# Graph attention layer on 8 cores: projected values kept in the own masks' tile, chunk work beside the projections

**Trace summary.** One profiled execution on the slowest core, in us unless ns is written; L12 is line 12 of the kernel. 1 busy time (PEld: TensorE's weight loads), 2 busy tenths in 40 slices (PEclk: granted clock), 3 DMA queues, 4 the chain that ended last, 5 costly groups with the idle time before them and its releaser, 6 DMA issues.

```text
span 455.7 us, 10558 instructions; the slowest of 8 cores (453.1 to 455.7 us)
## 1 busy us (share of the span) xinstructions
PE 432.6 (95%) x4083; PEld 378.2 (83%) x4083; DVE 405.5 (89%) x953; ACT 357.1 (78%) x704; POOL 75.0 (16%) x131
## 2 busy tenths in 40 slices
PE   8788999778999999999999999999999999999986
PEld 8677988567888888888888888888888888988774
DVE  2798859899999999999999999999999994858985
ACT  1244789999998999889889898989899853648692
POOL 1136400023325221223010101011010000000000
DMA  7828400355867697767765655555646210830001
GB/s 214 247 61 113 68 2 2 46 78 76 117 112 105 105 145 132 102 109 108 116 101 89 106 94 106 90 107 79 119 72 122 37 47 25 234 91 1 2 1 37
DMA packets 38530, 41.24 MB, mean 90 GB/s; under 512 B 5680, under 2 KB 29392, under 8 KB 38480
## 3 DMA queue, kind: packets, MB, share of 16 engines
q0 software_dynamic: 16432, 24.93, 38.3%
q1 hardware_dynamic: 21280, 14.69, 11.6%
q10 hardware_dynamic: 768, 0.95, 0.7%
HBM read 61.65 MB, written 3.83 MB: 144 GB/s over the span
## 4 chain that ended last, share of the span: by engine, by line
PE 77%; DVE 10%; ACT 7%; DMA 3%; issue 1%; SPq 0%; DVEq 0%; ACTq 0%
PE acc L1275 30%; PE acc L1287 30%; PE acc L235 6%; DMA work<-in_x 3%; PE acc L1405 2%; ACT work L435 1%; ACT yv L561 1%; ACT work L555 1%; DVE work L804 1%; DVE yv L791 1%; PE turn L1178 1%; DVE stats L712 1%; PE acc L1353 1%; PE acc L1352 1%; PE acc L1348 1%
## 5 line engine op out<-in xcount | busy, mean ns | idle before, releaser
L1287 PE MATMUL acc<-yv,work 128*128 128x257 f16 x1352 | 169.3, 273 | 7.9 <-DVE work L750 6.2
L1275 PE MATMUL acc<-yv,work 128*128 128x258 f16 x1352 | 169.7, 273 | 0.0
L1287 PEld LDWEIGHTS acc<-yv,work 128*128 128x128 f16 x1352 | 130.5, 97 | 27.5 <-DVE work L750 7.6
L1275 PEld LDWEIGHTS acc<-yv,work 128*128 128x128 f16 x1352 | 130.8, 97 | 18.3
L435 ACT ACTIVATE work<-work,bcol 128x256 f32<-128x256 f32 x338 | 142.0, 502 | 5.1 <-DVE work L750 5.1
L804 DVE SCALAR_TENSOR_TENSOR work<-work 128x256 f32<-128x256 f32 (+3 forms) x181 | 116.4, 646 | 1.6 <-ACT work L435 1.6
L750 DVE SCALAR_TENSOR_TENSOR work<-work 128x1280 f16<-128x1280 f16 (+1 forms) x65 | 100.1, 1542 | 3.0 <-ACT work L476 3.0
L476 ACT ACTIVATE work<-work 128x1280 f16<-128x1280 f32 (+1 forms) x65 | 84.9, 1307 | 7.3 <-DVE work L804 6.9
L341 POOL DMA_DIRECT2D work<-in_strips x65 | 35.4, 545 | 244.7 <-PE acc L1287 220.8
L235 PE MATMUL acc<-whi,ht 128*128 128x256 f16 (+2 forms) x224 | 39.8, 274 | 6.3 <-DVE ht L738 4.6
L235 PE MATMUL acc<-wlo,ht 128*128 128x256 f16 (+2 forms) x112 | 30.6, 274 | 0.0
(11 more groups left out here) (168 smaller groups left out, 544.9 us busy)
## 6 DMA issues: line engine op xcount, KB each, us to landing
work<-in_strips POOLq DMA_DIRECT2D x52, 320.0 KB, 5.0
work<-in_strips POOLq DMA_DIRECT2D x13, 384.0 KB, 5.5
xin<-in_x SPq DMA_DIRECT2D x13, 256.0 KB, 3.0
work<-h_rows SPq DMA_DIRECT2D x2, 1536.0 KB, 12.6
work<-in_x SPq DMA_DIRECT2D x3, 768.0 KB, 15.1
mask<-in_strips POOLq DMA_DIRECT2D x13, 128.0 KB, 5.6
h_rows<-hparts SPq DMA_DIRECT2D x13, 128.0 KB, 1.8
mask<-in_strips POOLq DMA_DIRECT2D x13, 80.0 KB, 5.7
```

The costliest lines, as they stand in the source:

```text
L1275: nc.tensor.matmul(bank_a(i)[:, 0:D + 2], a_ring[:, k % AR, j - a, c], yv[:, j, (Y_HI, Y_LO)[q], :], start=(j == 0 and q == 0), stop=(j == ...
L1287: mm = nc.tensor.matmul(bank_w(i)[:, 0:D + 1], x_ring[:, k % XR, q, j - a, c], yv[:, j, (V_HI, V_CROSS)[q], 0:D + 1], start=(j == 0 and q ...
```

**Starting point.**

| what | value |
|---|---|
| time, median of 3 | 458.21 us (458.16 to 458.72) |
| the profiled execution's own time | 457.53 us |
| its span on the slowest core | 455.7 us |
| TensorE matmul busy | 432.6 us, 95% |
| VectorE busy | 405.5 us, 89% |
| ScalarE busy | 357.1 us, 78% |

**Computes.**

```python
def _L0_gnn_ref(x, adj_a, adj_b, W_sa, a_sa, W_gcnb, b_gcnb, Wa, ba, Wb, bb):
    type_sum_a = adj_a @ x
    type_sum_b = adj_b @ x
    attn_a = sigmoid(concatenate([type_sum_a, x], axis=1) @ Wa.T + ba)
    attn_b = sigmoid(concatenate([type_sum_b, x], axis=1) @ Wb.T + bb)
    h = x @ W_sa                                   # "values"
    s_left, s_right = h @ a_sa[0, :Hd], h @ a_sa[0, Hd:]
    scores = s_left[:, None] + s_right[None, :]
    e = where(adj_a != 0, exp(-leaky_relu(scores, 0.01)), 0.0)
    attn = e / (sum(e, axis=1, keepdims=True) + 1e-05)
    x_a = attn @ h                                 # "attended sum"
    x_b = adj_b @ (x @ W_gcnb) + b_gcnb            # "near sum"
    return sigmoid(attn_a * x_a + attn_b * x_b)

h = maximum(_layernorm(x), 0.0)
x = x + _L0_gnn_ref(h, adj, adj, ...)
h = maximum(_layernorm(x), 0.0)
x = x + _L1_gnn_ref(h, adj, ...)                   # dense masked attention, own rows only
```

**Modification.** Three things. The 32-bit values (and the input rows) go from the rings into the tile of the own masks, which is loaded much later, except for the last six tiles, which lie in the last slot of the halves' ring; the raw weights go from the exponentials' ring to the first slots of the halves' ring. The exponentials of chunks 0, 1 and 2 are all issued between the projection pairs 4 to 12 (before: chunks 0 and 1, pairs 9 to 12), with the bounds of chunks 0 and 1 and the high and low half of chunk 0. After the projections the value tiles are split chunk by chunk between the steps of chunks 1 to 4 (before: all 26 at once), and TensorE does all five near sums of tile 0 of strip 1 before its first attended sum.

```diff
-    X_PARTS = [(0, 4), (4, 10), (10, 16), (16, 22), (22, 26)]
+    X_PARTS = [(0, 4), (4, 10), (10, 16), (16, 20), (20, 26)]
+    LOW_ROWS = 20
...
-        xall = region(w0 + v_at, T * D, F32).rearrange("p (t d) -> p t d", t=T)
-        wall = region(w0, KC * WCOLS, F32).rearrange("p (k c) -> p k c", k=KC)
...
+        x_low = mask1[:, :, :].rearrange("p t i -> p (t i)").bitcast(F32)[:, 0:LOW_ROWS * D].rearrange("p (t d) -> p t d", d=D)
+        x_high = region(x0 + (XR - 1) * X_BYTES, (T - LOW_ROWS) * D, F32).rearrange("p (t d) -> p t d", d=D)
+        def xall(a, z):
+            return x_low[:, a:z] if z <= LOW_ROWS else x_high[:, a - LOW_ROWS:z - LOW_ROWS]
+        wall = region(x0, KC * WCOLS, F32).rearrange("p (k c) -> p k c", k=KC)
...
-        SOON = CHUNKS[1][1] + 1
-        SOON_COLS = 8
-        EXP_AT = {9: (0, 0, 3), 10: (0, 3, 6), 11: (1, 6, 9), 12: (1, 9, 11)}
+        SOON = {4: (0, 6), 9: (6, 16)}
+        SLB0_AT = min(SOON)
+        EXP_AT = {4: (0, 0, 2), 5: (0, 2, 3), 6: (0, 3, 4), 7: (0, 4, 6), 9: (1, 6, 9), 10: (1, 9, 11), 11: (2, 11, 14), 12: (2, 14, 16)}
+        BOUND_AT, HIGH_AT, LOW_AT = {8: 0, 11: 1}, {8: 0}, {9: 0}
...
 ScalarE, in the loop over the pairs p:
                     expo(*EXP_AT[p])
+                if p in HIGH_AT:
+                    split_high(HIGH_AT[p])
+            split_high(1)
...
 ScalarE, after the projections:
+            act.wait_ge(bcol_ok, 3)
+            values_high(0)
+            values_high(1)
+            expo(3)
+            values_high(2)
+            split_high(2)
+            values_high(3)
+            expo(4)
+            values_high(4)
+            act.wait_ge(g_mm, 1)
+            nc.scalar.activation(g_hl[:, 0], acc[2][:, :].rearrange("p (m d) -> p m d", m=KC), ACT.Copy, scale=G_SCALE).then_inc(g_hi, 1)
+            split_high(3)
+            split_high(4)
+            spread(0)
...
 VectorE, in the loop over the pairs p:
-                if p == SOON_COLS - 1:
-                    columns_soon(0, SOON)
+                if p + 1 in SOON:
+                    a, z = SOON[p + 1]
+                    columns_soon(a, z)
+                    v.tensor_scalar(bcol[:, a:z], smt[:, a:z, 4], -0.99, LN_K, ALU.mult, ALU.add).then_inc(bcol_ok, 1)
...
-                if p == PAIRS - 2:
-                    bound(0, None)
+                if p in BOUND_AT:
+                    bound(BOUND_AT[p], None)
+                if p in LOW_AT:
+                    split_low(LOW_AT[p])
...
-            bound(1, None)
+            bound(2, None)
...
 VectorE, after the projections:
+            split_low(1)
+            values_low(0)
+            values_low(1)
+            bound(3, None)
+            values_low(2)
+            split_low(2)
+            values_low(3)
+            bound(4, None)
+            values_low(4)
...
+            split_low(3)
+            split_low(4)
+            gate_columns()
...
 TensorE:
-                if p == SOON_COLS:
+                if p == SLB0_AT:
                     pe.wait_ge(sm_ok, 1)
...
-                if k % CPS == 0 or k == NK - 2:
+                if k == CPS:
+                    for k2 in range(CPS, 2 * CPS):
+                        near(k2, 0)
+                    attended(k, 0)
+                    attended(k + 1, 0)
+                elif CPS + 1 < k < 2 * CPS:
+                    attended(k, 0)
+                elif k % CPS == 0 or k == NK - 2:
                     products(k, 0)
                     products(k + 1, 0)
```

More of the change, by code:

```diff
@@ L135, in build @@
         x_ring = region(x0, 2 * XR * CJ * SW, F16).rearrange("p (r q j i) -> p r q j i", r=XR, q=2, i=SW)
-        avec = region(w0 + (KC * WCOLS + 2 * D) * 4, 2 * D, F32)
-        v_at = WR * W_BYTES + XR * X_BYTES - T * D * 4
-        assert v_at >= (KC * WCOLS + 4 * D) * 4
-        xall = region(w0 + v_at, T * D, F32).rearrange("p (t d) -> p t d", t=T)
-        wall = region(w0, KC * WCOLS, F32).rearrange("p (k c) -> p k c", k=KC)
-        scrap = region(w0 + KC * WCOLS * 4, 2 * D, F32).rearrange("p (q c) -> p q c", q=2)
+        mask_bytes = T * OWN * 2
+        assert LOW_ROWS * D * 4 <= mask_bytes and (T - LOW_ROWS) * D * 4 == X_BYTES and LOW_ROWS % 2 == 0
+        x_low = mask1[:, :, :].rearrange("p t i -> p (t i)").bitcast(F32)[:, 0:LOW_ROWS * D].rearrange("p (t d) -> p t d", d=D)
[3 more added lines that the diff above has]
+        wall = region(x0, KC * WCOLS, F32).rearrange("p (k c) -> p k c", k=KC)
+        scrap = region(x0 + KC * WCOLS * 4, 2 * D, F32).rearrange("p (q c) -> p q c", q=2)
+        avec = region(x0 + (KC * WCOLS + 2 * D) * 4, 2 * D, F32)
+        assert (KC * WCOLS + 4 * D) * 4 <= (XR - 1) * X_BYTES
         rows = region(0, T * 2 * RW, F16).rearrange("p (t q c) -> p t q c", t=T, q=2)
@@ L252, in build @@
         LATE_HIGH = (5, 6, 7)
[L254 to L259, removed]
-        S_GROUPS = -(-(T - UT) // 4)
-        SOON = CHUNKS[1][1] + 1
-        SOON_COLS = 8
-        EXP_AT = {9: (0, 0, 3), 10: (0, 3, 6), 11: (1, 6, 9), 12: (1, 9, 11)}
-        assert SOON <= 2 * SOON_COLS - 2 and EXP_AT[12][2] == CHUNKS[1][1]
+        S_GROUPS = -(-(T - UT) // 4)
+        SOON = {4: (0, 6), 9: (6, 16)}
+        SLB0_AT = min(SOON)
+        EXP_AT = {4: (0, 0, 2), 5: (0, 2, 3), 6: (0, 3, 4), 7: (0, 4, 6), 9: (1, 6, 9), 10: (1, 9, 11), 11: (2, 11, 14), 12: (2, 14, 16)}
+        BOUND_AT, HIGH_AT, LOW_AT = {8: 0, 11: 1}, {8: 0}, {9: 0}
+        assert all(z <= 2 * p - 2 for p, (a, z) in SOON.items())
         def group_tiles(g):
@@ L285, in _ @@
             for n, (a, z) in enumerate(X_PARTS):
-                sp.dma_start(xall[:, a:z, :], x[a * P:z * P, :].rearrange("(t p) d -> p t d", p=P)).then_inc(x_loaded[n], 16)
+                sp.dma_start(xall(a, z), x[a * P:z * P, :].rearrange("(t p) d -> p t d", p=P)).then_inc(x_loaded[n], 16)
                 if n == 0:
@@ L355, in normalise @@
                     pool.wait_ge(xt_mm, (t - 4) // 2 + 1)
-                nc.gpsimd.tensor_scalar(hrow[:, t % 4, :], xall[:, t, :], rstd[:, t:t + 1], shift[:, t:t + 1], ALU.mult, ALU.add).then_inc(xn_ok, 1)
+                nc.gpsimd.tensor_scalar(hrow[:, t % 4, :], xall(t, t + 1)[:, 0], rstd[:, t:t + 1], shift[:, t:t + 1], ALU.mult, ALU.add).then_inc(xn_ok, 1)
             for t in range(X_PARTS[0][1]):
@@ L372, in _ @@
                     a = 2 * MASK_LOAD_AT[k]
+                    if a == 0:
+                        pool.wait_ge(v_lo, T)
                     for n in range(UT):
@@ L405, in v_keep @@
                 act.wait_ge(v_mm, p + 1)
-                nc.scalar.activation(xall[:, 2 * p:2 * p + 2, :], v_bank(p), ACT.Copy, scale=V_SCALE).then_inc(v_raw, 1)
+                nc.scalar.activation(xall(2 * p, 2 * p + 2), v_bank(p), ACT.Copy, scale=V_SCALE).then_inc(v_raw, 1)
             def v_high(t):
-                nc.scalar.activation(yv[:, t, V_HI, 0:D], xall[:, t, :], ACT.Copy, scale=ghat[:, t:t + 1]).then_inc(v_hi, 1)
+                nc.scalar.activation(yv[:, t, V_HI, 0:D], xall(t, t + 1)[:, 0], ACT.Copy, scale=ghat[:, t:t + 1]).then_inc(v_hi, 1)
             def weight_high(g):
@@ L431, in expo @@
                     act.wait_ge(part_lo, k - WR + 1)
-                elif V_UNDER_W[k]:
-                    act.wait_ge(v_lo, V_UNDER_W[k])
                 for j in range(a if j0 is None else j0, z if j1 is None else j1):
@@ L442, in turn_copy, with split_high @@
                                      ACT.Copy).then_inc(turn_out, 1)
+            def split_high(k):
+                s, a, z = chunk(k)
+                act.wait_ge(mask_ok, k + 1)
+                if k >= XR:
+                    act.wait_ge(chunk_done, k - XR + 1)
+                elif k == XR - 1:
+                    act.wait_ge(v_lo, T)
+                elif k == 0:
+                    act.wait_ge(w_split, len(GROUPS))
+                nc.scalar.activation(x_ring[:, k % XR, 0, 0:z - a], w_ring[:, k % WR, 0:z - a], ACT.Copy, scale=1.0 / (FINE + 1.0)).then_inc(part_hi, 1)
             weight_high(G_GC)
@@ L462, in _ @@
                     if p == min(EXP_AT):
-                        act.wait_ge(w_split, len(GROUPS))
-                        act.wait_ge(bcol_ok, 1)
                         act.wait_ge(slb0_ok, 1)
+                    act.wait_ge(bcol_ok, 1 + (EXP_AT[p][2] > SOON[SLB0_AT][1]))
                     expo(*EXP_AT[p])
[L469 to L476, removed]
+                if p in HIGH_AT:
+                    split_high(HIGH_AT[p])
+            split_high(1)
             def gate_tanh(i):
@@ L501, in _, with values_high @@
             columns()
[L502 to L507, removed]
+            def values_high(n):
+                for t in range(*CHUNKS[n]):
+                    v_high(t)
+            act.wait_ge(bcol_ok, 3)
[12 more added lines that the diff above has]
+            spread(0)
+            for k in range(CPS, NK + 4):
+                if CPS + 2 <= k < NK + 2:
                     split_high(k - 2)
+                if k == CPS + 1:
+                    spread(1)
```

(52 more changed lines are left out.)

**Outcome.** Run time went down by 1.0%.

The changed kernel takes 453.54 us (453.25 to 455.38, 4 runs) against 458.19 us (457.68 to 458.72, 4 runs) for the kernel before on the same chip. That is 4.65 us less, a ratio of 0.990 with a 95% interval of 0.9884 to 0.9917. The profiled execution's span is 451.6 us on its slowest core, core 2. One of the four runs with the values split at once (see the table) took 460.41 us in a slower state of the chip, with a lower TensorE clock on one die; the time given for it is the median of the three others.

The account below looks back on a forecast made before the run. TensorE, starved at the attended sums, was taken as the chain from 106 us, its gain capped by VectorE's advance plus part of the pulled sums: 458.2 - 5 + 1 = about 454.2 us, range 451.8 to 457.0.

Parts of the forecast that it names:

- The two engines' head start of 3 to 4 us: Behind the projections: ScalarE and VectorE moved work into earlier idle room, so strip 1's exponentials start 3 to 4 us earlier.
- The pulled near sums: Strip 1: 40 matmuls, 4.4 us, run ahead of its first attended sum, filling TensorE's wait; only a part counts.
- The loss of 1 us in the projections: ScalarE waits at pair 8 for VectorE's bound, then 1.48 us more; TensorE waits at pair 4 for columns: 1 us together.
- The rival of 463 us: Inside the projections: hand-overs delay evictions, TensorE loses 1 us in each of pairs 4 to 12; 463 us, slower 0.08.
- TensorE's whole wait of 7.9 us as a ceiling of the gain: At the attended sums: TensorE waits 7.9 us in all, 6.2 us for VectorE's low halves; the gain's ceiling.

**Why the prediction was right.**

The prediction was 454.2 us (451.8 to 457.0), made of 5 us gained behind the projections and 1 us lost in them. Measured were 453.54 us against 458.19, with 5.32 us gained there and 1.04 us lost. The main cause is that TensorE's wait at the attended sums of strips 0 and 1 shrank from 7.9 to 2.1 us (slowest core of each profile), and it has two parts: the chain of ScalarE and VectorE runs earlier, and TensorE spends what it still must wait on near sums that it would have to do later. Below, "the middle" is the time from the projections' end to the first near sum of strip 2's second tile, tile 5, as means of the eight cores; it was 63.88 us before and 58.56 us after.

**The two engines' head start of 3 to 4 us: right in size at its end, a little too large at its start.** VectorE's mixing of tile 2 (the first tile of strip 1; its last step, which takes the sums out of PSUM), the event that ends the effect, came 61.68 us after the projections' end before (128.91 - 67.23) and 58.50 us after the change (126.88 - 68.38): 3.18 us earlier. The exponentials of strip 1, which the prediction named as what starts 3 to 4 us earlier, start 24.47 us after the projections' end before and 22.36 us after the change, 2.1 us earlier; in its later chunks it is 2.8 to 2.9 us. With all 26 value tiles split at once they start at 21.14 us, and VectorE's mixing is done 4.4 us earlier than before: the new order of the values' work, which the prediction did not price, costs 1.2 us of the head start. With everything of the change but the pulled sums, four cores kept the 3.18 us (the middle fell from 63.88 to 60.7 us) and the other four lost 1.66 us again to a fallen clock; the time was 456.62 us.

**The pulled near sums add only a part of their 4.4 us: right, but the part was not worked out.** Tile 5's near sums use the PSUM bank of tile 2, so TensorE can start them only when VectorE has mixed tile 2. It used to start them 2.21 us after that, and now starts them 0.06 us after it. 3.18 us of head start and 2.15 us of used-up slack make the 5.3 us. The prediction took "a part" that made its sum about 5 us, without reading this lateness; that the sum came out so close is in part luck. TensorE cannot gain more from its own order, since it now waits 1.03 us at that very point. That the cap is VectorE's and ScalarE's was tested: with half of the values' work left out, and TensorE's work unchanged, the kernel took 451.32 us.

**Parts that add up to less than the whole: not foreseen, and in good part the clock.** The change without the pulled sums gave 1.5 us, the pulled sums in the kernel before gave 0.7 us, and 1.4 us with four turns put ahead of them (small products whose result ScalarE copies out between its exponentials, and which otherwise stand behind the pulled sums); all of the change gives 4.65 us. On the cores where the clock cost nothing the parts nearly add up. The first gives 3.18 us in the middle less the 1.04 us in the projections, 2.14 us. The pulled sums with the turns ahead give 1.81 us (63.88 to 62.07 us, seven cores). That is 3.95 of the 4.28 us. The 0.33 us left match VectorE's mixing of tile 2, which in the second kernel is done at 62.03 instead of 61.69 us; its cause is open. The times show less, because the slowest core counts and cores lost time to the clock: it fell on seven cores of the first kernel and on all eight of the second, and where no wait for VectorE came behind the drop it cost 1.66 us in the first and 0.67 us in the second. With all of the change it fell on none between 80 and 106 us. The delayed turns have a price of their own: with the pulled sums alone ScalarE waited 1.6 to 2.4 us for them, and the stretch from tile 5 to the end took 325.23 us; with the turns put ahead it was 324.70 us, as before.

**The loss of 1 us in the projections: the size was right, one of its two places (pairs 8 and 4 of the 13) wrong.** At pair 8 ScalarE waits 2.59 us for VectorE's bound and then does the high half for 1.48 us:

```profile
57.98 1.48 ACT L456 ACTIVATE work<-work 128x1536 f16<-128x1536 f32 x1 [2.59 <-DVE work L818]
...
61.77 0.28 PE L242 MATMUL acc<-whi,ht 128*128 128x262 f16 x1 [0.90 <-DVE ht L752]
```

The first line is ScalarE's, the second TensorE's, which then has its only new wait of the projections. From the turns ahead of it (60.27 us) to this matmul pass 1.50 us; in the kernel before the same step took 0.43 us (60.50 to 60.93), so it alone makes up the loss. At pair 4, where a second loss was expected, TensorE lost nothing: it already stood there for the weights' maxima (1.60 us before, 1.28 now), and the two new turns ran inside that wait; both kernels go on at 40.45 us.

**The rival of 463 us, in which hand-overs between the two engines cost TensorE 1 us in every pair from 4 to 12: did not come.** TensorE lost time in one pair only; ScalarE, busy 14.80 of 15 us from 60 to 75 us, kept up behind it.

**TensorE's whole wait of 7.9 us as a ceiling of the gain** holds: 2.1 us of it and the new 1.0 us are left, 4.8 us are gone. The middle shrank by 0.5 us more than that. An estimate from the rows: six waits have become three, and a wait is counted only from the modelled end of the matmul before it, which lies 0.16 us behind the time at which the next could start (273 ns long, 110 ns apart).

**What was carried by the change without being needed:** splitting the values chunk by chunk. With all 26 tiles split at once the changed kernel took 452.78 us, and its middle 57.34 instead of 58.56 us, because ScalarE then does not wait 1.28 us for the last value tiles to leave a ring slot.

**What to carry to other kernels.**

Where two engines hand work to a third, look for the last point at which the third depends on them, and note which one comes there first and by how much. A head start of the two counts up to that point, and reordered work of the third counts only as far as its lateness there; so measure that lateness before pulling work ahead. Before independent work is pulled in front of a starved stretch, check what small products of the same engine (here four turns) stand behind it in its order and who needs them: delayed behind the pulled sums, they cost 0.5 us later on. And where the metric is the slowest of several cores, compare the cores of a profile one by one before a loss is put down to a wait: here most of a loss that stood beside a wait of 2.4 us was there only on the cores whose clock had fallen.

**What the runs showed of the hardware.**

TensorE's clock fell in stretches with short waits only. In the kernel before, none of TensorE's waits between 80 and 106 us was longer than 2.3 us, yet the granted clock fell from 2.4 to 1.2 GHz for some 3 us on six of the eight cores, at different times; on cores 5 and 6, with the same waits, it did not. Core 1 shows it (its granted clock is 0.62 of the full one from 90 to 93 us, 1.00 on core 6), 20 attended sums in 3.89 us against 2.42 us on core 6:

```profile
87.70 0.71 PE L1287 MATMUL acc<-yv,work 128*128 128x257 f16 x5 [1.69 <-ACT work L476]
89.14 3.89 PE L1287 MATMUL acc<-yv,work 128*128 128x257 f16 x20 [0.73 <-DVE work L750]
93.85 2.37 PE L1287 MATMUL acc<-yv,work 128*128 128x257 f16 x20 [0.82 <-DVE work L750]
```

There it cost nothing, since the wait behind it shrank from 2.28 us (core 6) to 0.82 us: both cores reach the restart behind the last wait 38.6 us after the projections' end. With the pulled sums left out of the change, the same drop behind the last wait cost 1.66 us. In these runs what a clock drop costs was thus decided by whether a wait for somebody else still followed.

At the full clock ten matmuls of 257 columns start within 1.10 us, 110 ns apart. The Trainium skill's page "TensorE: Matmul & The Clock Gate", section "Back-to-back issue gap", puts the distance of isolated matmuls at N/2.4 + 2.5 ns, 109.6 ns for 257 columns, and says that it differs in streams in which weight loads and matmuls alternate. Here each matmul has its own weight load, and the trace still agrees with the figure for isolated ones.
